# Four table values loaded into registers at the head of a graph layer instead of behind its static part

## The chip, the cores and the metric

The kernel runs on one core of a Trainium2 chip. The metric is device time in microseconds, the median of several runs. The core has five engines with an instruction stream of their own: TensorE (PE in the profile; its weight loads are PEld), VectorE (DVE), ScalarE (ACT), GpSimd (POOL) and SyncE (SP). They meet through semaphores. [...]

## The reference: four graph layers on 12,500 nodes and 200,000 edges

Node features `x` are [12500, 64]. Every layer normalises the nodes, applies relu, sends a message along each edge, sums the messages by the edge's target node, multiplies the sums by weights and adds them to `x`. The edges are sorted by target node.

```
h = maximum(layernorm(x), 0); x += segment_sum((h @ W_rel)[type, src], dst) + b + h @ W_loop   # layer 0
h = maximum(layernorm(x), 0); x += concat(h, segment_sum(h[src], dst)) @ W.T + b               # layer 1
h = ...; m = relu(concat(h[src], h[dst], edge) @ W1 + b1) @ W2 + b2
         x += segment_mean(m, dst) + h @ Wn + bn                                               # layer 2
h = ...; m = concat(h[src], edge) @ W1 + b1; x += concat(h, segment_sum(m, dst)) @ W2 + b2     # layer 3
```

## The kernel before

Edges are handled in groups of 512 (four tiles of 128). For a group, GpSimd gathers the rows of the source nodes with four indirect DMAs into one of eight message buffers (`msg`), VectorE makes a selection matrix by comparing the target nodes with a row of numbers (`select`, line 1886, with `window_iota`), TensorE multiplies the two (`sum_up`, line 2371), and VectorE adds the 64 to 128 resulting columns to the sums of all nodes (`add_sums`, lines 1904 and 1906). When a block of 896 nodes has all its sums, its "node parts" follow: ScalarE copies the sums (`layer_stage`, line 1694), TensorE multiplies them by weights (line 2479), VectorE adds the product to `x` and normalises, and the rows for the next layer are stored.

Layer 0 also builds tables of edge counts, which layers 1 and 3 use: most of their edges are summed by multiplying such count tables, streamed from HBM in pieces (`multiply_piece`, line 2450), so that these layers gather 80 and 40 groups where layers 0 and 2 gather 368 and 392.

Every layer is a block of five programs, one per engine, between two barriers of all engines (the wait at line 199 is the second one). In each of VectorE's, ScalarE's and TensorE's programs two parts follow each other:

- the static part, written out group by group for edges that are sorted as expected, all but the last eight groups and the last node block;
- the general loop, `run` (line 1356): three nested loops whose bounds are read from small tables in on-chip memory. For the inputs here it does one pass with one block of eight groups (the layer's last 4,096 edges) and the last node block.

`run` begins with four table reads, `load_passes`, `load_last_block`, `load_first` and `load_first_block` (lines 1359 to 1362, made by the helpers at lines 1326 to 1339). Each is three instructions of the sequencer: a TENSOR_LOAD of one number into a register, a FUSED_REGOPS and a SEQ_ASSERT. Behind them the loop reads its schedule (line 1366) and enters (line 1368). VectorE's `edges` then makes the first selection, reads eight base columns (line 1344) and makes the second.

The order at the head of a layer matters here. TensorE's program opens with `pe.sem_inc(summed, PER)` (line 2322), which tells that all eight message buffers are free. GpSimd's program opens with `gather_group(0)`, which waits for that count (`pool.wait_ge(summed, q + SLOT_PER)`, line 1380), and afterwards each group waits for the sum eight groups earlier. VectorE's program opens with `window_iota` (line 1843) and some memsets, the longest of which clears the sums (line 1873), before the first `select`. ScalarE's opens with counts for SyncE and TensorE. GpSimd and SyncE read their own table values and are not touched.

The tables that are read are written before the layer begins: those for layer 0 in the setup, those for layers 1 to 3 at the end of layer 0.

Of the kernel before, what the change touches and what calls it, by code (L numbers as in the profile page):

```python
# [11 lines left out]
DVE_ENGINE = mybir.EngineType.DVE  # L12
SP_ENGINE = mybir.EngineType.SP
ACT_ENGINE = mybir.EngineType.Activation
PE_ENGINE = mybir.EngineType.PE
# [978 lines left out]
def layer_phase(nc, sem, layer, env):  # L994
# [178 lines left out]
    with ExitStack() as scope:  # L1173
# [62 lines left out]
        if build:  # L1236
# [29 lines left out]
            for words in 2 * [TILES * (DEG + 1)] + 2 * [TILES * P] + 2 * [TILES * FE]:  # L1266
# [19 lines left out]


            weight = [sum(tiles * (3 * width + 11) for width, tiles, _, _ in held) +
                      6 * sum(width for width, _, _, _ in held) + 12 for _, held in UNITS]
            units_before, u, spent = [0], 0, 0  # L1290
            for q in range(NG):
# [6 lines left out]
            tiles_before = [UNIT_TILES[u - 1] if u else 0 for u in units_before]  # L1298
            quads_before = [QUAD_OF[t - 1] + 1 if t else 0 for t in tiles_before]
            unit_of = [u for u, (_, held) in enumerate(UNITS) for f in held for _ in range(f[1])]  # L1300
            stored_at = {}
            for k, ends in enumerate(STRIP_UNITS):
# [23 lines left out]
        def load_passes(eng):  # L1326
            return eng.value_load(env["passes"][0:1, 0:1], min_val=1, max_val=MAX_PASSES)  # L1327

        def load_last(eng):
            return eng.value_load(control["last"][0:1, 0:1], min_val=1, max_val=ITERS)  # L1330

        def load_first(eng):
            return eng.value_load(control["first"][0:1, 0:1], min_val=0, max_val=ITERS - 1)

        def load_first_block(eng):
            return eng.value_load(control["first_block"][0:1, 0:1], min_val=0, max_val=NB - 1)

        def load_last_block(eng):
            return eng.value_load(control["last_block"][0:1, 0:1], min_val=1, max_val=NB)
# [13 lines left out]
                skip_runtime_bounds_check_because="the table holds nodes, or the spare columns behind them")  # L1353
            return values

        def run(eng, engine_type, edges, nodes, each_pass=None):


            n_passes = load_passes(eng)
            last_block = load_last_block(eng)  # L1360
            first = load_first(eng)
            first_block = load_first_block(eng)
            schedule = control["schedule"]
            with eng.Fori(0, n_passes) as p:
                with eng.Fori(0, last_block) as b:
                    _, (lo, hi) = nc.values_load_multi_w_load_instructions(
                        schedule[0:1, bass.ds(b, 2)], engines=[engine_type], min_val=0, max_val=ITERS)
                    with eng.If(lo < hi):
                        with eng.Fori(lo, hi) as i:
                            edges(NIT + p * ITERS + i, p, nc.s_assert_within(  # L1370
                                first + i, min_val=0, max_val=ITERS - 1,
                                skip_runtime_bounds_check_because="the schedule ends at ITERS"))
                    with eng.If(p == n_passes - 1):
                        nodes(nc.s_assert_within(
                            first_block + b, min_val=0, max_val=NB - 1,
                            skip_runtime_bounds_check_because="last_block is at most NB"), static_blocks + b)
                if each_pass:
                    each_pass(p)

        with nc.Block() as block:  # L1380
            @block.gpsimd
            def _(pool):
                of = table[0] if mlp else table

                def gather_group(q):
                    g, group = q % PER, FIRST * PER + q
                    padding = group * GE >= E
                    pool.wait_ge(summed, q + SLOT_PER)
                    for u in range(1 if padding else TILES):
                        at = group * TILES + u  # L1390
                        nc.gpsimd.indirect_dma_start(  # L1391
                            msg[g][:, u, 0:2 * D if dense else width], None, of,
                            bass.IndirectOffsetOnAxis(ap=idx[:, at:at + 1], axis=0),
                        ).then_inc(gathered[g], 16 * TILES if padding else 16)

                def gather_slot(n, r, g):
                    pool.wait_ge(idx_in[g], r * 16 + 16)
                    pool.wait_ge(summed, n * PER + g + SLOT_PER)
                    pool.sem_inc(gather_begun, 1)
                    for u in range(TILES):  # L1400
                        nc.gpsimd.indirect_dma_start(  # L1401
                            msg[g][:, u, 0:2 * D if dense else width], None, of,
                            bass.IndirectOffsetOnAxis(ap=idx_slot[g][:, u:u + 1], axis=0),
                        ).then_inc(gathered[g], 16)

                for q in range(NG):
                    gather_group(q)
                last = load_last(pool)
                with pool.Fori(0, load_passes(pool)) as p:
                    with pool.Fori(0, last) as i:  # L1410
                        for g in range(PER):
                            gather_slot(NIT + p * ITERS + i, p * ITERS + i, g)
# [190 lines left out]

            @block.scalar
            def _(act):
                if mlp:
                    act.sem_inc(flip_ready, 1)
                act.sem_inc(stored, 16 * stores)
# [143 lines left out]
                def node_parts(parts, b, m):  # L1752
                    for part in parts:
                        node_part(part, b, m)
# [56 lines left out]
                if dense:  # L1811
                    for z in range(LAST_STEP):
                        if z in parts_at:
                            node_parts(*parts_at[z])
                run(act, ACT_ENGINE, edges, nodes)
                if nxt == 2:
                    act.wait_ge(tail_stored, 16)
                    spare_at = static_blocks % 2
# [21 lines left out]

            @block.vector
            def _(dve):
                nc.vector.tensor_scalar(window_iota, iota[:, :], masked[:, 0:1], None, ALU.add).then_inc(shifted, 1)
                if layer == 0:
                    nc.vector.memset(stage[D:D + 1, :], 1.0)
# [34 lines left out]
                def select(n, i, g, span=P):  # L1880

                    j = g % SLOTS
                    dve.wait_ge(summed, n * PER + g + SLOT)
                    rel = rel_dst[:, bass.ds((i * PER + g) * TILES, TILES)]
                    to = sel_bf[j] if mlp else sel[j]
                    nc.vector.tensor_tensor(to[:, :, 0:span], rel.unsqueeze(2).to_broadcast([P, TILES, span]),  # L1886
                                            window_iota[:, 0:span].unsqueeze(1).to_broadcast([P, TILES, span]),
                                            ALU.is_equal).then_inc(sel_ready, 1)
# [424 lines left out]
                if mlp:  # L2313
                    first = nc.s_assert_within(load_first(dve), min_val=0, max_val=ITERS - 1,
                                               skip_runtime_bounds_check_because="the table holds iterations")
                    for g in range(3):
                        select(NIT, first, g)
                run(dve, DVE_ENGINE, edges, nodes, next_window)

            @block.tensor  # L2320
            def _(pe):
                pe.sem_inc(summed, PER)
                if build:
                    pe.wait_ge(ones_ready, 3)
# [253 lines left out]
                if build:  # L2578
                    pe.wait_ge(control_step, 5)
                    pe.wait_ge(evacuated, len(UNITS))  # L2580
                    nc.tensor.matmul(unit_ps[0][:, 0:2], ones[:, :], found[:, :], start=True, stop=True
                                     ).then_inc(cert_summed, 1)
                run(pe, PE_ENGINE, edges, nodes)


# [23 lines left out]
```

## Time and profile before

| | us |
|---|---|
| median of 3 runs | 4891.92 (4891.19 to 4899.01) |
| the profiled execution, its own time | 4898.91 |
| span of that execution, first to last instruction | 4896.6 |
| PE busy | 3947.6 (81%) |
| POOL busy | 3565.8 (73%) |
| DVE busy | 2812.1 (57%) |
| ACT busy | 2189.3 (45%) |

Busy time leaves out the sequencers' work (registers, branches, waits) and the issue of DMAs. GpSimd's share leaves out the 0.30 us between two of its gathers. In the trace the layers begin at 246.2, 2198.7, 2683.6 and 4680.0 us and the last one ends at 4896.6 us; what precedes is the setup and the first products.

### The profile page before, as it was taken

Reading aid. Unit: us, or ns where it says so; the run is one execution under the profiler, and the core shown is the slowest. Engines: PE = TensorE matmul, PEld = TensorE weight load, DVE = VectorE, ACT = ScalarE, POOL = GpSimd, SP = SyncE. Lnnn points to the kernel's source line nnn. Section 1 sums busy time; section 2 is a strip of 40 time slices with the busy share of each in tenths; the row PEclk is TensorE's granted clock in tenths of the full one; section 3 lists DMA queues with packets and bytes.
Section 4 is the critical chain, followed back from the end, with each engine's and each line's share of the span. In section 5 each row is a group of like instructions: output and inputs, shape, how many; then the busy total and the mean of one; then the engine's idle time right before and its main releaser. Section 6 shows DMA issues by size and latency. Waiting matters only on the chain. (4 is left out here: it accounts for less than half of the span.)

```text
span 4896.6 us, 76281 instructions
## 1 busy us (share of the span) xinstructions
PE 3947.6 (81%) x24430; PEld 2705.4 (55%) x24445; DVE 2812.1 (57%) x7269; ACT 2189.3 (45%) x3826; POOL 3565.8 (73%) x3738
## 2 busy tenths in 40 slices
PE   5865677777788877759996888888888999999876
PEld 3454566554444443434553666666666666666643
DVE  6586999977665676644443333234445556566434
ACT  4610257777777888830111444433333333333300
POOL 7777577777777777757772777777777777777756
PEclk8955557878755688769997888889999999999888
DMA  7921233443433444339884433344545566666376
GB/s 239 370 57 35 56 90 121 132 134 121 133 120 119 134 142 140 128 92 311 286 295 125 108 102 104 88 120 119 138 126 146 156 170 173 171 169 174 98 216 175
DMA packets 583249, 726.23 MB, mean 148 GB/s; under 512 B 138580, under 2 KB 464056, under 8 KB 572248
## 3 DMA queue, kind: packets, MB, share of 16 engines
q1 hardware_dynamic: 395674, 512.28, 31.9%
q0 software_dynamic: 118064, 176.98, 15.0%
q10 hardware_dynamic: 69134, 32.22, 2.4%
q8 instruction: 201, 3.29, 0.3%
q14 instruction: 176, 1.44, 0.1%
HBM read 506.09 MB, written 220.68 MB: 148 GB/s over the span
## 5 line engine op out<-in xcount | busy, mean ns | idle before, releaser
L1391 POOL DMA_INDIRECT layer_msg<-snd_table,idx_src x1536 | 1460.1, 951 | 546.0 <-issue 461.5
L1391 POOL DMA_INDIRECT layer_msg<-rel_table,idx_rel x1440 | 1401.6, 973 | 493.8 <-issue 421.5
L1677 ACT CAST early_room<-layer_unit_ps 128x700 fp8e4<-128x700 f32 (+5 forms) x1371 | 1116.0, 883 | 485.4 <-PE layer_unit_ps L2431 372.0
L2431 PE MATMUL layer_unit_ps<-layer_hot_room,layer_low_hot 128*128 128x350 bf16 (+6 forms) x5172 | 959.9, 332 | 307.0 <-ACT early_room L1677 198.3
L2371 PE MATMUL layer_sum_ps<-layer_sel,layer_msg 128*97 128x24 f32 (+21 forms) x6560 | 904.9, 285 | 328.5 <-DMA layer_msg<-rel_table,idx_rel 124.4
L2371 PEld LDWEIGHTS layer_sum_ps<-layer_sel,layer_msg 128*128 128x128 f32 (+2 forms) x6560 | 898.2, 211 | 442.2 <-issue 251.9
L2431 PEld LDWEIGHTS layer_unit_ps<-layer_hot_room,layer_low_hot 128*128 128x128 bf16 x5172 | 452.2, 125 | 730.5 <-ACT early_room L1677 553.1
L1894 DVE TENSOR_TENSOR layer_msg<-layer_pre_ps,layer_msg 128x512 f32<-128x512 f32 x392 | 270.6, 690 | 921.4 <-DMA layer_msg<-snd_table,idx_src 769.5
L2030 DVE TENSOR_SCALAR layer_hot_room<-count_iota,frame_key 128x686 bf16<-128x686 f16 (+6 forms) x2586 | 696.6, 334 | 0.0
L2354 PEld LDWEIGHTS layer_pre_ps<-layer_rcv,layer_sel_t 128*128 128x128 f32 x3144 | 460.3, 211 | 220.3 <-issue 220.3
L1391 POOL DMA_INDIRECT layer_msg<-h_table,idx_src x416 | 400.4, 962 | 180.6 <-issue 123.4
L2450 PE MATMUL layer_panel_ps<-layer_piece,layer_pairs 128*128 128x504 fp8e4 (+3 forms) x2156 | 490.9, 382 | 23.5 <-DMA layer_piece<-counts 23.5
L1644 ACT COPY layer_attr_t<-layer_flip_ps 128x128 f32<-128x128 f32 x394 | 104.4, 265 | 901.4 <-PE layer_flip_ps L2343 890.2
L2354 PE MATMUL layer_pre_ps<-layer_rcv,layer_sel_t 128*128 128x128 f32 x3144 | 456.8, 293 | 0.0
L2351 PE MATMUL layer_pre_ps<-w_edge,layer_attr_t 128*128 128x512 f32 x786 | 453.9, 662 | 0.0
L2024 DVE TENSOR_TENSOR layer_low_hot<-low_key,layer_window_iota 128x512 bf16<-128x512 bf16 x647 | 437.3, 676 | 11.4 <-PE layer_unit_ps L2431 10.9
L2468 PE MATMUL layer_unit_ps<-layer_unit_room,layer_pair 128*128 128x504 fp8e4 (+4 forms) x1470 | 347.9, 377 | 73.4 <-DVE acc L2105 69.9
L1654 ACT ACTIVATE layer_msg<-layer_msg 128x512 f32<-128x512 f32 x392 | 249.9, 637 | 234.8 <-DVE layer_msg L1894 234.1
L2450 PEld LDWEIGHTS layer_panel_ps<-layer_piece,layer_pairs 128*128 128x128 f16 x2156 | 208.5, 100 | 251.2 <-issue 35.1
L1906 DVE TENSOR_TENSOR acc<-acc,layer_sum_ps 64x72 f32 (+12 forms) x488 | 100.1, 205 | 362.5 <-PE layer_sum_ps L2371 348.3
L1886 DVE TENSOR_TENSOR layer_sel_bf<-rel_dst,layer_window_iota 128x512 bf16<-128x512 f32 x395 | 266.6, 676 | 47.3 <-PE layer_sum_ps L2371 44.3
L2468 PEld LDWEIGHTS layer_unit_ps<-layer_unit_room,layer_pair 128*128 128x128 f16 x1470 | 137.5, 98 | 209.9 <-DVE acc L2105 83.7
(294 smaller groups left out, 4073.2 us busy)
## 6 DMA issues: line engine op xcount, KB each, us to landing
counts<-early_room SPq DMA_DIRECT2D x48, 1543.5 KB
layer_unit_room<-counts SPq DMA_DIRECT2D x120, 441.0 KB
rel_table<-first_rows SPq DMA_DIRECT2D x98, 512.0 KB
layer_attr<-in_edge_attr_dram SPq DMA_DIRECT2D x766, 64.0 KB
layer_piece<-counts SPq DMA_DIRECT2D x24, 1575.0 KB
layer_rcv<-rcv_table SPq DMA_DIRECT2D x396, 64.0 KB
counts<-early_room SPq DMA_DIRECT2D x16, 1568.0 KB
layer_msg<-snd_table,idx_src POOLq DMA_INDIRECT x1536
```

Of the source, the lines that this page charges most:

```text
L1391: nc.gpsimd.indirect_dma_start(msg[g][:, u, 0:2 * D if dense else width], None, of, bass.IndirectOffsetOnAxis(ap=idx[:, at:at + 1], axis=0 ...
L1677: nc.scalar.copy(to[:, :, col:col + w].rearrange("p (v h) c -> p v h c", v=2), of.rearrange("p v (h c) -> p v h c", c=w), saturate=False). ...
L1886: nc.vector.tensor_tensor(to[:, :, 0:span], rel.unsqueeze(2).to_broadcast([P, TILES, span]), window_iota[:, 0:span].unsqueeze(1).to_broadc ...
L1894: nc.vector.tensor_tensor(rows_of, pre_ps[g % 2][:, :], rows_of, ALU.add).then_inc(pre_added, 1)
L2024: nc.vector.tensor_tensor(low_hot[k % HOT][:, :, :], low_key[:, at:at + TILES].unsqueeze(2).to_broadcast([P, TILES, P]), window_iota.unsqu ...
L2030: last = nc.vector.tensor_scalar(frame_hot[k % HOT][:, u, HOT_END - HI * width:HOT_END], count_iota[:, 0:HI * width], frame_key[:, at + u: ...
L2351: nc.tensor.matmul(pre_ps[g % 2][:, :], attr_t[g % 2][:, :], w_edge[:, :], start=True, stop=False)
L2354: last = nc.tensor.matmul(pre_ps[g % 2][:, u * H:(u + 1) * H], sel_t[g % 2][:, u * P:(u + 1) * P], rcv[j][:, :], start=False, stop=u == TI ...
L2371: last = nc.tensor.matmul(sum_ps[g % 2][0:rows, 0:span], msg[g][:, u, 0:rows], sel[j][:, u, 0:span], start=u == 0, stop=u == TILES - 1)
L2431: last = nc.tensor.matmul(to[:, half, :, at:at + width], low_hot[k % HOT][:, j, :], hot[:, half * HALF_ROWS * width:(half + 1) * HALF_ROWS ...
L2450: last = nc.tensor.matmul(panel_ps[k % 2][:, 0:held * cols].rearrange("p (s c) -> p s c", s=held), pairs[:, (w - ROW0) // KW, (w % KW) * 2 ...
L2468: last = nc.tensor.matmul(unit_ps[:, 0:held * cols].rearrange("p (s c) -> p s c", s=held), pair_of(b)[:, k, :, :].rearrange("p t f -> p (t ...
```

## The change

The four reads leave `run` and become a function of their own, which ScalarE, VectorE and TensorE call as the first thing of their program of a layer. `run` gets the four registers handed in. Nothing else changes; the registers now live through the static part.

```diff
-        def run(eng, engine_type, edges, nodes, each_pass=None):
-            n_passes = load_passes(eng)
-            last_block = load_last_block(eng)
-            first = load_first(eng)
-            first_block = load_first_block(eng)
+        def load_ahead(eng):
+            return (load_passes(eng), load_last_block(eng), load_first(eng), load_first_block(eng))
+
+        def run(eng, engine_type, edges, nodes, ahead, each_pass=None):
+            n_passes, last_block, first, first_block = ahead
...
             @block.scalar
             def _(act):
+                ahead = load_ahead(act)
                 if mlp:
                     act.sem_inc(flip_ready, 1)
...
-                run(act, ACT_ENGINE, edges, nodes)
+                run(act, ACT_ENGINE, edges, nodes, ahead)
...
             @block.vector
             def _(dve):
+                ahead = load_ahead(dve)
                 nc.vector.tensor_scalar(window_iota, iota[:, :], masked[:, 0:1], None, ALU.add).then_inc(shifted, 1)
...
-                run(dve, DVE_ENGINE, edges, nodes, next_window)
+                run(dve, DVE_ENGINE, edges, nodes, ahead, next_window)
...
             @block.tensor
             def _(pe):
+                ahead = load_ahead(pe)
                 pe.sem_inc(summed, PER)
...
-                run(pe, PE_ENGINE, edges, nodes)
+                run(pe, PE_ENGINE, edges, nodes, ahead)
```

## Rows read from the trace of the kernel before

**Rows 1.** GpSimd in layers 0, 2, 3, first to last gather: stretch, length, busy (instructions), PEclk, DMA, GB/s.

```profile
246.00:2173.00 1927.00, 1432.39 (x1472) 0.69 0.36 110
2683.50:4653.00 1969.50, 1490.96 (x1568) 0.91 0.49 135
4680.00:4882.00 202.00, 152.43 (x160) 0.89 0.78 231
```

**Rows 2.** GpSimd's waits (us in total, times, longest): whole span, then layers 2 and 3.

```profile
POOL layer_msg L1391 <- PE layer_sum_ps L2371: 71.3, 86, 9.7
...
POOL layer_msg L1391 <- PE layer_sum_ps L2371: 7.3, 24, 0.3
```

**Rows 3.** GpSimd's timeline, first gather of each layer: start, duration, engine, line, [idle before <-releaser].

```profile
246.93 0.94 POOL L1391 DMA_INDIRECT layer_msg<-rel_table,idx_rel  x1 [10.12 <-PEq L2322]
2199.41 0.94 POOL L1391 DMA_INDIRECT layer_msg<-h_table,idx_src  x1 [26.64 <-PEq L2322]
2684.30 0.94 POOL L1391 DMA_INDIRECT layer_msg<-snd_table,idx_src  x1 [78.14 <-PEq L2322]
4680.69 0.94 POOL L1391 DMA_INDIRECT layer_msg<-h_table,idx_src  x1 [27.82 <-PEq L2322]
```

**Rows 4.** TensorE's sequencer by line (ns min/median/max, first to last start): whole span, layer 1, layer 2.

```profile
L1327 PEldq TENSOR_LOAD <-passes x4: 308/312/492, 2138.7 to 4855.7; - x4
L1333 PEldq TENSOR_LOAD <-first x4: 297/472/736, 2140.2 to 4857.1; - x4
L1364 PEldq MOVE  x8: 29/35/38, 2142.0 to 4858.4; - x8
...
L1327 PEldq TENSOR_LOAD <-passes x1: 308/308/308, 2646.3 to 2646.3; - x1
L1364 PEldq MOVE  x2: 37/38/38, 2649.3 to 2649.4; - x2
...
L1327 PEldq TENSOR_LOAD <-passes x1: 314/314/314, 4628.3 to 4628.3; - x1
L1364 PEldq MOVE  x2: 29/32/35, 4631.0 to 4631.0; - x2
```

**Rows 5.** VectorE's sequencer by line at the end of layer 1.

```profile
L1327 DVEq TENSOR_LOAD <-passes x1: 310/310/310, 2643.2 to 2643.2; - x1
L1364 DVEq MOVE  x2: 36/40/43, 2645.7 to 2645.8; - x2
```

**Rows 6.** Timeline of TensorE at the head of layer 2: its first sum.

```profile
2708.76 0.96 PE L2371 MATMUL layer_sum_ps<-layer_sel,layer_msg 128*128 128x8 f32 x8
```

**Rows 7.** Timelines of VectorE and TensorE in layer 1: first selection, first sum, a later sum.

```profile
2216.76 0.75 DVE L1886 TENSOR_TENSOR layer_sel<-rel_dst,layer_window_iota 128x256 f16<-128x256 f32 x2
...
2217.28 0.37 PE L2371 MATMUL layer_sum_ps<-layer_sel,layer_msg 128*128 128x64 f16 x4 [4.79 <-issue]
...
2304.36 0.28 PE L2371 MATMUL layer_sum_ps<-layer_sel,layer_msg 128*128 128x64 f16 x4 [1.55 <-DMA layer_msg<-h_table,idx_src]
```

**Rows 8.** Timelines of VectorE and TensorE at the end of layer 1.

```profile
2648.07 0.69 DVE L1886 TENSOR_TENSOR layer_sel<-rel_dst,layer_window_iota 128x512 f16<-128x512 f32 x1 [4.90 <-issue]
2651.30 0.69 DVE L1886 TENSOR_TENSOR layer_sel<-rel_dst,layer_window_iota 128x512 f16<-128x512 f32 x1 [2.54 <-issue]
2652.47 0.29 DVE L1904 TENSOR_TENSOR acc<-acc,layer_sum_ps 64x128 f32 x1 [0.48 <-PE layer_sum_ps L2371]
...
2646.24 3.36 PE L2505 MATMUL layer_row_ps<-wc,layer_ht 97*128 97x128 f32 x14 [0.56 <-ACT layer_ht L1723]
2651.54 1.14 PE L2371 MATMUL layer_sum_ps<-layer_sel,layer_msg 128*128 128x128 f16 x8 [1.94 <-issue]
```

**Rows 9.** Timelines at the ends of layers 0, 2, 3: what takes the last gathered group.

```profile
2176.89 2.02 PE L2371 MATMUL layer_sum_ps<-layer_sel,layer_msg 128*97 128x128 f32 x8 [4.91 <-DMA layer_msg<-rel_table,layer_idx]
...
4656.84 0.69 DVE L1894 TENSOR_TENSOR layer_msg<-layer_pre_ps,layer_msg 128x512 f32<-128x512 f32 x1 [4.50 <-DMA layer_msg<-snd_table,layer_idx]
...
4885.47 0.58 PE L2371 MATMUL layer_sum_ps<-layer_sel,layer_msg 128*128 128x128 f16 x4 [6.52 <-DMA layer_msg<-h_table,layer_idx]
```

## The prediction

> **What bounds the kernel now.** I read the busy time by stretch first, because the four layers have different limits. The reader is to add the idle time between two gathers, 0.30 us, to GpSimd's busy time. In layer 2 that is 1,491.0 + 1,568 × 0.30 = 1,961 of 1,969.5 us, in layer 3 152.4 + 160 × 0.30 = 200 of 202 us: GpSimd issues gathers from the layer's first moment to its last without a pause. In layer 0 it is 1,432.4 + 442 = 1,874 of 1,927 us, so some 50 us are stalls [rows 1]. The table of waits, read second, names them: 71.3 us for the sums on TensorE over the whole span, the longest 9.7, but in layers 2 and 3 never more than 0.3, which is the ordinary pause [rows 2]. So three layers out of four last as long as GpSimd's line of gathers, and what counts there is when the line begins and what follows its end.
>
> Layer 1 is the other kind. Before layer 2's first gather GpSimd has been idle for 78.14 us [rows 3], so its gathers in layer 1 end 78 us before that, at 2606; what is left is TensorE's and VectorE's work.
>
> Third I looked at the timeline around each barrier, at the heads of layers and at their ends, since the change moves work from the one to the other.
>
> **The change part by part.**
>
> *How long four reads last.* The sequencer's rows tell it: from the start of the read of `passes` to the first instruction behind the four reads (the MOVE at line 1364). On TensorE that is 2142.0 − 2138.7 = 3.3 us in layer 0, 2649.3 − 2646.3 = 3.0 in layer 1, 4631.0 − 4628.3 = 2.7 in layer 2, and 4858.4 − 4855.7 = 2.7 in layer 3 (there the row gives the second of two MOVEs, so it is nearer 2.6) [rows 4]. The mean is 2.9 us. The difference between the layers is in the loads: most take 0.31 us, single ones 0.49 or 0.74 [rows 4]. On VectorE the four last 2645.7 − 2643.2 = 2.5 us [rows 5].
>
> [...]
>
> *What is added at the head.* TensorE's count that frees the message buffers (line 2322) now stands behind its four reads. In all four layers GpSimd's first gather is released by just this count: its rows end with "<-PEq L2322", after 10, 27, 78 and 28 us of idle time [rows 3]. Nothing covers the delay, as GpSimd has been waiting and has nothing else to do. So the first gather comes 2.9 us later in each layer. In layers 2 and 3 the line has no pause that could take it up [rows 1, 2], so the layer ends 2.9 us later. In layer 0 the stalls are waits for TensorE's sums, and TensorE falls behind with groups that GpSimd itself delivered late; so I let the 2.9 us pass there too. The other bound in layer 0 is zero, if the stalls swallow it.
>
> The four reads on VectorE and ScalarE stand beside those of TensorE. Behind VectorE's 2.5 us are queued `window_iota`, the memsets and the first selection, and TensorE's first sum waits for that. Where GpSimd's line decides, this is covered: in layer 2 the first sum ends at 2708.76 + 0.96 = 2709.7 [rows 6], and GpSimd needs its buffer only for the ninth group, 32 gathers of 1.25 us (0.94 and 0.30) after 2684.3 [rows 3], at 2724.3. The cover is 14.6 us, and without it every us of VectorE's delay would reach GpSimd. In layer 1 VectorE's delay is open: TensorE has been idle for 4.79 us when its first sum begins, 0.5 us after the start of the selection it waits for [rows 7]. There TensorE starts 2.5 us later, and soon it is 2.9, because later sums wait for gathers (1.55 us at 2304) [rows 7], which come 2.9 us later. ScalarE's counts are needed by SyncE and TensorE only later; I cost them at nothing behind the others.
>
> *What is taken away at the end.* The reads vanish between the static part and the loop. In layers 0, 2 and 3 this gains nothing: the last of the eight groups waits for its gather, 4.91, 4.50 and 6.52 us [rows 9], and the gathers come one after the other as GpSimd issues them. VectorE, TensorE and ScalarE reach the loop earlier and wait longer. In layer 1 it gains, since all gathers are long there. VectorE's first selection comes 2.5 us earlier, at 2645.6 instead of 2648.07, and the second at 2648.8 instead of 2651.30. TensorE's first sum then no longer waits for its sequencer, but for its own matmuls: the fourteen of line 2505 run from 2646.24 to 2649.60, and the idle time before the sum is 1.94 us [rows 8]. So the sum begins 1.94 us earlier, and VectorE's addition, which was released by that sum [rows 8], follows it. From there the eight groups and the last block are a chain, and all of it moves by 1.94 us. What is late next is the end of those fourteen matmuls.
>
> *The sum.* Heads: 4 × 2.9 = 11.6. End of layer 1: −1.9. Together +9.7 us, 2.9 each from layers 0, 2 and 3 and 1.0 from layer 1. With the shortest reads (2.65) it is 4 × 2.65 − 1.94 = 8.7, with the longest (3.3) 11.3. The profiled execution took 4898.9 us (2.3 around its span of 4896.6), so its successor would take 4908.6. The median of the runs shown is 7.0 us lower, 4891.9, and the same sum gives 4901.6 us. 0.2% of this time is 9.8 us, about what a measurement can tell from no change; the forecast lies on that line.
>
> **The rivals.**
>
> *A: the starved heads cost nothing, and the kernel is not slower.* This needs slack behind GpSimd's line in the three layers that it fills: the line begins 2.9 us later, and the end comes when it came before. For it speaks layer 0, with its 50 us of stalls; against it that layers 2 and 3 have no wait on a sum over 0.3 us [rows 2] and end with a wait for the last gather [rows 9]. Layer 1 alone would then count, and if TensorE made good its late start there as well, 1.9 us would be gained: 4890.0. It decides from the point where GpSimd's later waits for sums shrink by as much as its start was delayed. If it holds in layer 0 alone, the sum is 9.7 − 2.9 = 6.8: 4898.7.
>
> *B: every end gives something back.* If the entry of the loop on VectorE and TensorE decided at all four ends, as in layer 1, they would return 4 × 1.94 = 7.8 and leave 11.6 − 7.8 = 3.8: 4895.7. Against it stand the three waits for the last gather of 4.5 us and more [rows 9], each longer than the reads.
>
> *C: the reads collide.* At the ends the engines come to their reads one after the other; at the head TensorE, VectorE and ScalarE leave the barrier together and read the same four numbers in step, and SyncE reads one as well. If every load then took the 0.74 us of the longest in the trace [rows 4], a read would last 0.43 more than at 0.31, a head 2.65 + 4 × 0.43 = 4.4, and the sum would be 4 × 4.4 − 1.94 = 15.7: 4907.6. For it speaks that long loads occur; against it that three of four layers' reads last 3.0 us or less.
>
> *D: the reads stay where they were used,* because the registers are filled only at the loop. Nothing moves: 4891.9.
>
> **How the numbers follow.** Forecast, with anything between 8.7 and 11.3 us: 62%. A: 11%, over half of it in layer 0 alone. B: 7%. C, wholly or half: 16%. D: 4%. Measuring adds some 4 us to either side, as the runs shown lie 8 us apart. Slower by over 0.2% are nearly all of C (15%) and half of the forecast (32%): 47%. Within 0.2% are the other half of the forecast (29%) and most of A, B and D: 47%. Faster by over 0.2% needs A, together with a lucky measurement or a return at the ends that I do not see, 6%. The range reaches from 4893, which takes in B and A in layer 0 alone, to 4910, which takes in C with 2 us for the measurement; A in full, D and what lies above C stay outside with under 20%.
>
> **What would show it.** In the trace after, the first gather of each layer should still be released by TensorE's count, and should stand 2.9 us further behind the barrier than before; the reads should stand ahead of that count and last 2.6 to 3.3 us. GpSimd's lines in layers 2 and 3 should be as long as before, 1,969 and 202 us. The last sum's wait for its gather at the ends of layers 0, 2 and 3 should stay. In layer 1 the idle time before the loop's first sum should fall from 1.94 to near zero, and TensorE's idle time before the layer's first sum should rise from 4.79 to about 7.3. The prediction is wrong if GpSimd's first gather is not later, if a line becomes shorter by what its start lost, if the ends of layers 0, 2 and 3 come earlier against their last gather, or if the reads at a head last 4 us and more.

## The result, and the profile after

| | us |
|---|---|
| before, median of 14 runs | 4890.9 (4886.57 to 4899.01) |
| after, median of 14 runs | 4902.62 (4896.2 to 4905.76) |
| after / before | 1.0018 [1.001, 1.0025] |
| profiled execution of after, its own time and span | 4903.43, 4901.2 |

The ratio is +8.8 us, with an interval from 4.9 to 12.2. The kernel is slower clear of its noise, and by a little less than the 0.2% that the prediction took as its bound. The forecast was +9.7 us. (The two medians in the table lie 11.7 us apart; what follows goes by the measured ratio.)

The page of the kernel after, its busy times: all engines stand within 1% of before, so this view cannot show the loss; the change moves only TENSOR_LOAD, FUSED_REGOPS and SEQ_ASSERT, which have rows of their own in the trace (PEldq for TensorE, DVEq for VectorE, ACTq for ScalarE: what is called an engine's sequencer here), and these rows are not counted as busy. On TensorE the four reads fill 2.5 to 2.9 us of such rows in each layer, as shown below.

```profile
PE 3923.9 (80%) x24430; PEld 2690.3 (55%) x24445; DVE 2814.2 (57%) x7269; ACT 2190.7 (45%) x3826; POOL 3568.8 (73%) x3738
```

GpSimd's timeline in the kernel after, the first gather of each layer (start, duration, engine, line, [idle before <-releaser]), answers to [rows 3].

```profile
251.37 0.94 POOL L1392 DMA_INDIRECT layer_msg<-rel_table,idx_rel  x1 [12.78 <-PEq L1336]
...
2205.92 0.94 POOL L1392 DMA_INDIRECT layer_msg<-h_table,idx_src  x1 [28.93 <-PEq L1336]
...
2685.26 0.94 POOL L1392 DMA_INDIRECT layer_msg<-snd_table,idx_src  x1 [72.70 <-PEq L1336]
...
4686.02 0.94 POOL L1392 DMA_INDIRECT layer_msg<-h_table,idx_src  x1 [30.11 <-PEq L1336]
```

All four are released by line 1336, the last of the four reads: TensorE's count has no instruction of its own in the trace, the gathers wait for that line's SEQ_ASSERT, of 18 ns. Against the instruction of TensorE's barrier (line 199), the gathers start 3.27, 3.05, 3.00 and 3.00 us later, where it was 0.73 in each layer before. The delay is 2.5, 2.3, 2.3 and 2.3 us. The idle times in brackets can't be subtracted for that: GpSimd's own last work of the layer before sets where they begin (78.14 us in [rows 3] has become 72.70, because layer 1 was shorter).

TensorE's sequencer in the kernel after, the first and the fourth read, whole span (ns min/median/max, first and last start), answers to [rows 4]:

```profile
L1327 PEldq TENSOR_LOAD <-passes x4: 305/308/486, 248.2 to 4683.2; - x4
L1327 PEldq FUSED_REGOPS  x4: 168/168/168, 248.8 to 4683.5; - x4
...
L1336 PEldq TENSOR_LOAD <-first_block x4: 298/300/302, 250.5 to 4685.2; - x4
L1336 PEldq FUSED_REGOPS  x4: 146/146/146, 250.9 to 4685.5; - x4
L1336 PEldq SEQ_ASSERT  x4: 18/18/18, 251.1 to 4685.7; - x4
```

From the first load (248.2) to the last assertion (251.1) it is 2.9 us in layer 0, and 4685.7 − 4683.2 = 2.5 in layer 3. Only one load in the first group is long (486 ns); the 736 ns of [rows 4] do not come back, although three engines now read side by side.

The delay is less than the reads take. In the kernel before, the count is an instruction of its own on TensorE's sequencer:

```profile
L2322 PEldq EVENT_SEMAPHORE  x4: 51/51/51, 246.3 to 4680.1; - x4
```

The count stands 2.83, 2.62, 2.56 and 2.55 us further behind the barrier than before. But the first gather starts 0.58 us behind the start of that count in the kernel before and 0.29 us behind that of the assertion after, the same in all four layers. So 0.29 us of the reads are covered at each head; by what, no run shows.

GpSimd's windows in the kernel after from the first to the last gather of layers 0, 2 and 3 (length, busy, PEclk, DMA share, GB/s), which answer to [rows 1], and its waits for the sums in layers 2 and 3 ([rows 2]; us, times, longest):

```profile
248.00:2176.50 1928.50, 1431.97 (x1472) 0.70 0.36 110
2685.00:4655.50 1970.50, 1492.72 (x1568) 0.91 0.49 135
4683.00:4886.00 203.00, 151.53 (x160) 0.89 0.77 230
```

```profile
POOL layer_msg L1392 <- PE layer_sum_ps L2375: 7.9, 26, 0.3
```

The lines of gathers are as long as before (1,970.5 against 1,969.5 us in layer 2, 203 against 202 in layer 3, with edges cut to half a us; from the first gather's start to the last one's it is 1,969.7 against 1,967.6 and 199.2 against 199.9). Nothing behind the late start was shortened.

The ends of layers 0, 2 and 3 in the kernel after ([rows 9]): the last group still waits for its gather, 5.15, 5.35 and 6.45 us. From the last gather's start to the layer's end it is 26.82, 28.06 and 15.92 us, against 26.85, 28.03 and 16.01 before, so no end came earlier against its last gather.

```profile
2181.09 2.02 PE L2375 MATMUL layer_sum_ps<-layer_sel,layer_msg 128*97 128x128 f32 x8 [5.15 <-DMA layer_msg<-rel_table,layer_idx]
...
4659.92 0.69 DVE L1897 TENSOR_TENSOR layer_msg<-layer_pre_ps,layer_msg 128x512 f32<-128x512 f32 x1 [5.35 <-DMA layer_msg<-snd_table,layer_idx]
...
4890.00 0.59 PE L2375 MATMUL layer_sum_ps<-layer_sel,layer_msg 128*128 128x128 f16 x4 [6.45 <-DMA layer_msg<-h_table,layer_idx]
```

Layer 1, head and end, in the kernel after (timelines of VectorE and TensorE), answering to [rows 7, 8]:

```profile
2223.99 0.37 PE L2375 MATMUL layer_sum_ps<-layer_sel,layer_msg 128*128 128x64 f16 x4 [7.85 <-issue]
...
2647.08 3.36 PE L2509 MATMUL layer_row_ps<-wc,layer_ht 97*128 97x128 f32 x14 [0.56 <-ACT layer_ht L1725]
2650.23 1.06 PE L2375 MATMUL layer_sum_ps<-layer_sel,layer_msg 128*128 128x128 f16 x8
...
2646.43 0.69 DVE L1889 TENSOR_TENSOR layer_sel<-rel_dst,layer_window_iota 128x512 f16<-128x512 f32 x1 [2.41 <-issue]
2649.62 0.69 DVE L1889 TENSOR_TENSOR layer_sel<-rel_dst,layer_window_iota 128x512 f16<-128x512 f32 x1 [2.50 <-issue]
2651.19 0.29 DVE L1907 TENSOR_TENSOR acc<-acc,layer_sum_ps 64x128 f32 x1 [0.89 <-PE layer_sum_ps L2375]
```

Measure the end from the start of the fourteen matmuls, which is 2646.24 in [rows 8] and 2647.08 here. The loop's first sum stood 5.30 us behind it and now stands 3.15 behind, without a wait; the addition moved from 6.23 to 4.11. The end of layer 1 is 2.1 us shorter. At the head of layer 1, TensorE's idle time before its first sum rose from 4.79 to 7.85 us.

### The profile page after: what moved, and what is told of

The parts are those of the page before. It is cut to its first block and busy times, and to the rows that moved or that the text cites. A ratio compares the mean times of both kernels' runs of the same rounds, so it can differ in the third digit from the quotient of the medians.

```text
span 4901.2 us, 76273 instructions
## 1 busy us (share of the span) xinstructions
PE 3923.9 (80%) x24430; PEld 2690.3 (55%) x24445; DVE 2814.2 (57%) x7269; ACT 2190.7 (45%) x3826; POOL 3568.8 (73%) x3738
```

## The experiments

Layer lengths below are taken from one barrier's instruction on TensorE (line 199) to the next, the last layer's to the end of the span, in one profile of each run. Single profiles scatter: seven profiles whose first gathers are not delayed (the kernel before twice, and the runs below named count_first, covered, covered_again, dve_act_only and sixteen_count_first) have a layer 0 of 1944.3 to 1952.5 us and a layer 2 of 1995.2 to 2001.1. Most of this scatter is the time that GpSimd's gathers themselves take: in layer 0 of the two profiles of the covered order it is 1,432.67 and 1,425.76 us for the same 1,472 gathers, and the layer takes 1952.05 and 1944.32 us. So steps of 2 us are read from intervals inside a layer, or from a layer's length without its gathers' busy time, and sums from the timed ratios.

The repeats come first, since they tell what the timings can resolve.

**before_again**: the kernel before, once more. 

> The kernel before once more, for a second profile. Every theory: ratio 1.000 within 0.1%. Lengths of the layers from barrier to barrier should repeat the first profile's (1952.5, 484.9, 1996.4, 216.7 us). If layer 1 comes out several us shorter or layer 2 several us longer here too, then the 5.5 us by which the changed kernel's profile is shorter in layer 1 and the 4.4 us by which it is longer in layer 2 are scatter of single executions; if all four repeat within 1 us, they belong to the change.

Measured 4899.96 us, ratio 1.0000 [0.9991, 1.0009]. Differences under some 4 us are not told apart.

**after_again**: the changed kernel, once more. 

> The changed kernel once more, for a second profile and a second ratio. Theory count, with the sizes now known (heads 2.3 to 2.5 us in layers 0, 2 and 3; in layer 1 the end 2.0 earlier and the late head taken up, wholly or in part, by TensorE's last wait for a count piece): +4.9 to +7.4 us, ratio 1.0010 to 1.0015. The theory of the prediction (2.9 a head, nothing taken up): +9.7, ratio 1.0020. In the profile the last wait for a piece in layer 1 (3.1, 1.3, 1.1, 2.0 us where TensorE was not late, absent in the changed kernel) should again be shorter than 1 us or absent.

Measured 4909.87 us, ratio 1.0016 [1.0007, 1.0025], or +7.8 us. The slowdown repeats, a little above the range expected and within the noise. The last wait for a count piece in layer 1, expected under 1 us, was 1.27.

**pe_only**: only TensorE reads ahead.

```diff
-                ahead = load_ahead(act)
...
-                run(act, ACT_ENGINE, edges, nodes, ahead)
+                run(act, ACT_ENGINE, edges, nodes, load_ahead(act))
...
-                ahead = load_ahead(dve)
...
-                run(dve, DVE_ENGINE, edges, nodes, ahead, next_window)
+                run(dve, DVE_ENGINE, edges, nodes, load_ahead(dve), next_window)
```

> TensorE alone reads ahead; VectorE and ScalarE read at the loop's entry. Theory count (the delay of TensorE's first count starves GpSimd, 2.3 us at each head as the changed kernel's profile shows): 4 x 2.3 = +9.2, the end of layer 1 returns at most 0.4 because VectorE's second selection, which its own reads still hold up, ends at 2651.99 and its addition began at 2652.47: +8.8 us, ratio 1.0018. Theory absorbed (stalls behind GpSimd's line take the delay up): 0 to +2.3. Theory collisions (the reads of three engines at the head cost more than one engine's): clearly less than the whole change, under +6.

Measured 4907.81 us, ratio 1.0015 [1.0006, 1.0025], +7.3 us. TensorE's four reads by themselves cost what the whole change costs, within the interval. The end of layer 1, timelines of TensorE and VectorE in this kernel:

```profile
2644.81 3.36 PE L2507 MATMUL layer_row_ps<-wc,layer_ht 97*128 97x128 f32 x14 [0.56 <-ACT layer_ht L1724]
2647.96 0.63 PE L2373 MATMUL layer_sum_ps<-layer_sel,layer_msg 128*128 128x128 f16 x4
2650.66 0.59 PE L2373 MATMUL layer_sum_ps<-layer_sel,layer_msg 128*128 128x128 f16 x4 [2.06 <-issue]
...
2646.64 0.69 DVE L1887 TENSOR_TENSOR layer_sel<-rel_dst,layer_window_iota 128x512 f16<-128x512 f32 x1 [4.90 <-issue]
2649.87 0.69 DVE L1887 TENSOR_TENSOR layer_sel<-rel_dst,layer_window_iota 128x512 f16<-128x512 f32 x1 [2.54 <-issue]
2650.59 0.29 DVE L1905 TENSOR_TENSOR acc<-acc,layer_sum_ps 64x128 f32 x1
```

TensorE's first sum is early here (no wait, 3.15 us behind the fourteen matmuls), but VectorE still reads its table before the first selection, so its second selection comes late, the addition follows that one and not the sum, and TensorE's second sum waits 2.06 us. The addition stands 2650.59 − 2644.81 = 5.78 us behind the fourteen matmuls; of the 2.1 us only 0.45 are gained.

**dve_act_only**: VectorE and ScalarE read ahead, TensorE at the loop as before.

```diff
-                ahead = load_ahead(pe)
                 pe.sem_inc(summed, PER)
...
-                run(pe, PE_ENGINE, edges, nodes, ahead)
+                run(pe, PE_ENGINE, edges, nodes, load_ahead(pe))
```

> VectorE and ScalarE alone read ahead; TensorE reads at the loop's entry. Theory count: GpSimd starts on time, 0 in layers 0, 2 and 3. End of layer 1: TensorE's own reads still end its sequencer's way at 2651.3, so the loop's first sum keeps its idle time of about 1.9 us and the end returns 0 to 0.4 us. Layer 1's first selection is 2.5 us late, taken up in part: 0 to +2.5 us in all, ratio 1.0000 to 1.0005. If instead VectorE's reads alone hold the loop's entry, the end of layer 1 is 1.9 us shorter (47 us from its last piece on, not 49).

Measured 4903.2 us, ratio 1.0005 [0.9996, 1.0014]: +2.5 us, not told apart from none. The first gathers are back at 0.73 us behind the barrier. Its end of layer 1, on TensorE and VectorE, is the mirror image of the last one:

```profile
2642.72 3.36 PE L2508 MATMUL layer_row_ps<-wc,layer_ht 97*128 97x128 f32 x14 [0.56 <-ACT layer_ht L1725]
2647.99 1.03 PE L2374 MATMUL layer_sum_ps<-layer_sel,layer_msg 128*128 128x128 f16 x8 [1.90 <-issue]
...
2645.25 0.69 DVE L1889 TENSOR_TENSOR layer_sel<-rel_dst,layer_window_iota 128x512 f16<-128x512 f32 x1 [2.51 <-issue]
2648.91 0.29 DVE L1907 TENSOR_TENSOR acc<-acc,layer_sum_ps 64x128 f32 x1 [2.97 <-PE layer_sum_ps L2374]
```

Now VectorE's second selection is ready and TensorE's sequencer is late: the sum has its old wait (1.90 us), and the addition, 6.19 us behind the fourteen matmuls, is where it was (6.23). The gain at the end of layer 1 needs both engines' reads out of the way.

**count_first**: all three read ahead, but TensorE only after its count.

```diff
-                ahead = load_ahead(pe)
                 pe.sem_inc(summed, PER)
+                ahead = load_ahead(pe)
```

> All three engines read ahead, but TensorE gives its count of free buffers first and reads behind it. Theory count: GpSimd's first gathers come 0.73 us after the barrier again, layers 0, 2 and 3 as before; layer 1 keeps VectorE's late first selection (+2.5) and the earlier end (-1.8): between -1.8 and +0.7 us in all, ratio 0.9996 to 1.0001. Theory that the reads themselves cost, wherever they stand at the head (VectorE's and ScalarE's reads, collisions): still +7 or more.

Measured 4898.12 us, ratio 0.9999 [0.999, 1.0008]. One line's place takes the whole slowdown away. GpSimd's timeline in this kernel, the first gathers of layers 0 and 3, 0.73 us behind the barrier again and released by the count's own line:

```profile
247.37 0.95 POOL L1392 DMA_INDIRECT layer_msg<-rel_table,idx_rel  x1 [10.05 <-PEq L2325]
...
4675.15 0.94 POOL L1392 DMA_INDIRECT layer_msg<-h_table,idx_src  x1 [27.77 <-PEq L2325]
```

**covered** and **covered_again**: each engine's reads stand behind what others wait for at the head: ScalarE's behind its counts and its store of zeros, VectorE's behind the long memset, TensorE's behind its opening counts.

```diff
-                ahead = load_ahead(act)
...
+                ahead = load_ahead(act)
...
-                ahead = load_ahead(dve)
...
                     dve.sem_inc(pre_added, PER)
+                ahead = load_ahead(dve)
                 dve.wait_ge(shifted, 1)
...
-                ahead = load_ahead(pe)
                 pe.sem_inc(summed, PER)
...
+                ahead = load_ahead(pe)
```

> All three engines read ahead of the static part but behind their heads: TensorE behind its counts (and layer 0's first products), VectorE behind the memset of the sums, ScalarE behind its counts. Theory count: heads as before, first selection of layer 1 as before (18.1 us after the barrier), the end of layer 1 returns 1.8: -1.8 us, ratio 0.9996, which the times cannot tell from 1.000 but the profile shows in the idle time before the first sum of layer 1's loop (1.94 to about 0.1). Theory absorbed and theory that the ends give something back in all layers: -7 us.

Measured 4898.0 us, ratio 0.9993 [0.9984, 1.0002].

> The kernel with the reads behind the heads once more, for a second ratio. Theory count: -2.0 us (the end of layer 1 alone), ratio 0.9996; the end of layer 1 again 47 us from its last static block on, and GpSimd's first gathers 0.73 us behind the barriers.

Measured 4891.15 us, ratio 0.9995 [0.9986, 1.0004]. In both, layer 1's first sum is punctual again (18.61 us behind the barrier, as before, against 21.12 after), and its end keeps the gain: 47.0 and 46.6 us from the last static block (the start of its matmuls with the weights) to the next barrier, against 49.0 and 49.5 in the two profiles of the kernel before. That is a gain of 2 us where one can look, which the timings allow (−3.4 and −2.4 us) and do not show: both intervals hold 1. This order beats the changed kernel (each measured against the kernel before, their intervals do not overlap), and it isn't shown to beat the kernel before.

**sixteen**: sixteen reads ahead in place of four, before the count.

```diff
         def load_ahead(eng):
+            for _ in range(3):
+                load_passes(eng), load_last_block(eng), load_first(eng), load_first_block(eng)
             return (load_passes(eng), load_last_block(eng), load_first(eng), load_first_block(eng))
```

> The changed kernel with the four reads made four times over at each head, 16 in all. Theory count: each head of layers 0, 2 and 3 is 2.4 + 12 x 0.66 = 10.3 us late and passes whole, 31 us; layer 1 starts 10 us late, less up to 3 taken up by the wait for the last piece and 2.0 returned at its end: +5 to +8. Together +36 to +39 us, ratio 1.0074 to 1.0080. Theory absorbed in layer 0's stalls: 10 less, +26 to +29. Theory collisions: a read lasts 1.1 us instead of 0.66 and the sum is over +55.

Measured 4938.67 us, ratio 1.0079 [1.0065, 1.0093], +38.7 us. GpSimd's timeline in this kernel, first gathers of layers 0, 1 and 2:

```profile
260.18 0.95 POOL L1394 DMA_INDIRECT layer_msg<-rel_table,idx_rel  x1 [20.36 <-PEq L1336]
...
2221.58 0.95 POOL L1394 DMA_INDIRECT layer_msg<-h_table,idx_src  x1 [36.97 <-PEq L1336]
...
2709.18 0.94 POOL L1394 DMA_INDIRECT layer_msg<-snd_table,idx_src  x1 [79.58 <-PEq L1336]
```

They stand 11.05, 10.75, 10.75 and (layer 3) 10.85 us behind the barrier, 7.8 more than with four reads, or 0.65 for each of the twelve. Layers 0, 2 and 3 are 12.5, 11.7 and 9.5 us longer than the mean of the seven profiles named above, so what the head loses comes out at the end, whole. Layer 1 is 4.2 us longer than in the two profiles of the kernel before, a little less than expected, and 9.3 us longer than in the covered order, whose end is as short.

**sixteen_count_first**: the same sixteen, behind the count.

> 16 reads at each head again, but TensorE gives its count of free buffers ahead of them. Theory count: GpSimd's gathers start on time, so layers 0, 2 and 3 stay as before (VectorE's 10 us lie inside the cover of 14.6 us and more that GpSimd's ring of eight buffers gives); layer 1 alone pays, +10 less up to 3 less 2.0: +5 to +8 us, ratio 1.0010 to 1.0016. Theory that reads cost wherever they stand at the head: as with 16 reads ahead of the count, +36.

Measured 4899.89 us, ratio 1.0001 [0.9992, 1.001]. This missed: I had expected layer 1 to keep much of its late head. TensorE's timeline in this kernel, its first sum of layer 1:

```profile
2224.94 0.37 PE L2377 MATMUL layer_sum_ps<-layer_sel,layer_msg 128*128 128x64 f16 x4 [13.58 <-issue]
```

The first sum is 28.87 us behind the barrier, 10.3 later than before. At a fixed point near the end, a transpose (post_ps) that waits 1.69 us in both kernels, it is 4.4 later (387.2 us behind the barrier against 382.8), and the layer takes 482.9 us, against 484.9 and 481.9 in the two profiles of the kernel before. TensorE, late by itself, made up 6 of the 10 us up to that point. The gathers were punctual here, and its waits for them fell from 7.3 to 3.1 us; that explains the larger part of it. The shorter end gave back 2 more.

**entry_twelve**: the opposite of the change. The kernel before, with twelve reads at the loop's entry in place of four.

```diff
+            for _ in range(2):
+                load_passes(eng), load_last_block(eng), load_first(eng), load_first_block(eng)
             n_passes = load_passes(eng)
```

> The kernel before with eight reads more at the loop's entry on all three engines, 12 in all. Theory count: only the end of layer 1 sees the loop's entry, so it becomes 8 x 0.66 = 5.3 us longer there (49.2 to 54.5 us from the last static block on); at the ends of layers 0 and 3 the last group still waits for its gather, 0; layer 2 has its eight groups 2.98 us apart on TensorE and may lose 0 to 2. Together +5 to +7 us, ratio 1.0010 to 1.0015. Theory that every end sees the entry: +21, ratio 1.0043.

Measured 4903.61 us, ratio 1.0017 [1.0008, 1.0026], +8.3 us. TensorE's timeline in this kernel, the last gathered group of layer 0, the loop's first sum of layer 1, the last group of layer 2 (no wait) and of layer 3:

```profile
2177.66 2.02 PE L2373 MATMUL layer_sum_ps<-layer_sel,layer_msg 128*97 128x128 f32 x8 [5.33 <-DMA layer_msg<-rel_table,layer_idx]
...
2654.71 1.03 PE L2373 MATMUL layer_sum_ps<-layer_sel,layer_msg 128*128 128x128 f16 x8 [7.93 <-issue]
...
4669.28 1.08 PE L2373 MATMUL layer_sum_ps<-layer_sel,layer_msg 128*128 128x128 f32 x8
...
4895.12 0.59 PE L2373 MATMUL layer_sum_ps<-layer_sel,layer_msg 128*128 128x128 f16 x4 [6.41 <-DMA layer_msg<-h_table,layer_idx]
```

The eight more reads cost 5.2 to 5.8 us at each entry on TensorE's sequencer (8.0 to 8.8 us from the first load to the MOVE, where it was 2.6 to 3.3). At the ends of layers 0 and 3 they are hidden: the wait for the last gather stays what it was [rows 9]. Layer 1's end, open, grows by 6.8 us (56.05 from the last static block to the barrier, mean before 49.2). At layer 2's end no wait is left, and the last sum ends 12.6 us after the last gather's start, where it was 7.5: 5.1 us, where I had expected 0 to 2. That end I had read by VectorE's wait for the gather, 4.50 us [rows 9]. What TensorE had left shows in its own timeline in the kernel before, 1.94 us ahead of the last sum:

```profile
4658.34 1.13 PE L2371 MATMUL layer_sum_ps<-layer_sel,layer_msg 128*128 128x128 f32 x8 [1.94 <-DVE layer_hidden_acc L1906]
```

Besides, the first looped group of layer 2 ran at a granted clock of 0.50 in this profile and of 1.00 in that of the kernel before. TensorE's windows over this group and the stretch behind it, in the kernel with twelve reads (length, busy, PEclk, DMA share, GB/s):

```profile
4644.00:4648.00 4.00, 3.64 (x14) 0.50 0.17 49
4649.00:4669.00 20.00, 20.00 (x155) 1.00 0.47 73
```

In the kernel before, TensorE was idle ahead of that group for 0.92 us and not 6.22:

```profile
4633.00:4635.00 2.00, 1.81 (x13) 1.00 0.38 91
```

From the group's first matmul to its sum it was 4648.35 − 4644.36 = 4.0 us against 4635.28 − 4633.19 = 2.1. So 5.3 for the reads (6.22 − 0.92) and 1.9 for the group at 0.50, less 1.9 of cover, is 5.3, near the 5.1 measured. That the reads lowered the clock is not shown: it was 0.50 ahead of the idle time in both profiles (4634.5 to 4638.1 us with twelve reads, 4628.1 to 4630.4 before). In before_again, with 0.84 us of idle time, the group ran at 0.50 as well and took 4.0 us; the timeline lists no wait ahead of the last sum there, and that sum still ended 7.6 us after the last gather's start. Against that profile the reads alone (6.22 − 0.84 = 5.4) come near the 5.1.

## Why the prediction was right

**TensorE's reads delay GpSimd: right.** The first gathers are released from behind the reads; moving the count by one line (count_first) takes the slowdown away, TensorE's reads alone (pe_only) make it, and sixteen reads in place of four make +38.7 us in place of some 8. Rival D (nothing moves) falls with the first rows, rival B (every end gives back) with the ends' waits, which were there already and only kept or grew.

**2.9 us for a head: too much.** The delay was 2.3 to 2.5 us. I had averaged reads at the loop's entry, with loads of up to 736 ns among them [rows 4]. At the head they are the short ones, 0.30 us, and the count, which the trace shows at the last assertion, comes 2.6 us later (2.8 in layer 0). And that nothing covers the delay was wrong by 0.29 us: the gather follows the count by that much less than before. Rival C, loads that collide, is refuted for these reads. Over layers 0, 2 and 3 the term is 2.5 + 2.3 + 2.3 = 7.1 us instead of 8.7. By their lengths in the mean, layers 0, 2 and 3 of the three runs with this delay (after, after_again, pe_only) are 3.1, 3.6 and 2.5 us longer than in the seven profiles without it. Without the busy time of the gathers, which scatters by itself, they are 2.8, 2.4 and 2.1 us longer, 7.3 in all, and in none of the three layers do the two groups overlap. With sixteen reads it is 10.9, 10.4 and 10.0, for heads delayed by 10.3, 10.0 and 10.1.

**Layer 0 passes its delay: right,** and it was the open one. Rival A would have had its stalls shrink by what the start lost. GpSimd's waits for sums in layer 0 alone (us, times, longest), first in the kernel before, then after, then with sixteen reads:

```profile
POOL layer_msg L1391 <- PE layer_sum_ps L2371: 62.2, 56, 9.7
```

```profile
POOL layer_msg L1392 <- PE layer_sum_ps L2375: 55.9, 36, 9.7
```

```profile
POOL layer_msg L1394 <- PE layer_sum_ps L2377: 56.5, 38, 9.7
```

The sums fall by 6 us, but so do the counts, by 20 and 18, and an ordinary pause of 0.30 us counts as such a wait when a sum came in it. Without these pauses it is 62.2 − 56 × 0.30 = 45.4, 55.9 − 36 × 0.30 = 45.1 and 56.5 − 38 × 0.30 = 45.1 us. The line itself says the same: from the first gather's start to the last one's, layer 0 takes 1,924.7 us after and 1,923.5 with sixteen reads, against 1,916.8 to 1,924.9 in the seven profiles without delay. The stalls took up nothing.

**Layer 1, +1.0 us: too much, and its sign is open.** Its end gave 2.1 us, as forecast (1.94). The head's delay of 2.3 us is there at the fixed point in its last part (385.05 and 386.35 us behind the barrier in the two profiles after, 382.82 and 383.73 in those before). How much of it reaches the end is not settled. Some 31 us behind that point comes a matmul on a piece of the count table. TensorE's timeline in the kernel before, where it waited for that piece's DMA:

```profile
2616.20 2.74 PE L2450 MATMUL layer_panel_ps<-layer_piece,layer_pairs 128*128 128x512 fp8e4 x6 [3.12 <-DMA layer_piece<-counts]
```

The same matmul in the kernel after, with no wait:

```profile
2619.34 2.75 PE L2454 MATMUL layer_panel_ps<-layer_piece,layer_pairs 128*128 128x512 fp8e4 x12
```

The layer was 479.4 and 481.7 us in two profiles after, 484.9 and 481.9 before: 2.8 shorter in the mean, as if the delay were lost in this wait, a cover that I did not look for. But in the covered order, whose first gathers and first sum are punctual and whose end is as short as after, the layer was 478.3 us both times, 2.3 shorter than after. By that comparison the whole delay comes through, and layer 1 costs 2.3 − 2.1 = +0.2 us; the 9.3 of 10.0 us with sixteen reads speak for it too. The wait varies by itself: 3.12 and 1.32 us in the two profiles before, 1.07 and 0.61 in the covered order, none and 1.27 in the two after. So layer 1's term lies between −2.8 and +0.2 us, and these profiles do not say where.

**The sum.** By intervals in the traces the loss is 7.1 us in layers 0, 2 and 3 and between −2.8 and +0.2 in layer 1, so 4.3 to 7.3 us in all. Timed it was +8.8 [4.9, 12.2], and +7.8 with after_again; the upper value lies inside both intervals. My +9.7 lay nearer to the timed ratio than the traces do at their lower end, but two of its terms were too high, by 1.6 and by 0.8 to 3.8 us, so part of that agreement is luck. Whether some us are missing between the traces and the clock stays open; timings that do not tell differences under 4 us apart can't settle it.

## What to carry to other kernels

Before work is put "ahead of everything", see which semaphore count stands next in that program and who is idle for it: here four register reads in front of one count cost what the engine behind it lost, 2.3 to 2.5 us, in each of the three layers whose length that engine's gathers set, and behind the count they cost nothing that could be measured. Work moved out of an engine's tail paid here only when both engines seen to hold that tail were rid of it (2.1 us at the end of layer 1, against 0.45 and 0.04 with the reads of one moved), and only where the chain wasn't waiting for a transfer anyway (4.5 to 6.5 us at the other three ends). How much cover is left is read on each engine of the chain, or found by putting in more of the hidden work: the end where VectorE waited 4.5 us had 1.9 on TensorE in one profile, and no listed wait in the second profile of the same kernel.

## What was not expected of the hardware

Reads of the same table values by three engines at once did not lengthen each other: at the heads of layers 1 to 3 of the kernel after a load took TensorE 0.30 to 0.31 us, the same as in pe_only, where it read without VectorE and ScalarE (0.30 to 0.32), VectorE 0.30 to 0.32 and ScalarE 0.28 to 0.29. The first load of layer 0 took 0.48 to 0.56 us on the three, and 0.49 on TensorE in pe_only too. A read costs TensorE's sequencer 0.65 us in all, of which the load is less than half (0.30, then 0.15 to 0.17 for FUSED_REGOPS, 0.02 for the assertion). And the same program differs from one execution to the next by up to 8 us in one layer (layer 0 of the covered order: 1952.05 and 1944.32 us). Nearly all of that is in the gathers, which took 974 and 969 ns each on GpSimd, not in waits. In sets of eleven runs of one kernel the total spreads by 7 to 18 us.
